# Semaphore waits that an engine has already made are left out, and the steps stand in another order: eight graph layers, eight cores

### What does this kernel compute?

```python
# x (128 graphs, 128 nodes, 128 features), adj (128, 128)
h = jnp.maximum(_layernorm(x), 0.0); x = x + _L0_gnn_ref(h, adj, adj, ...)   # gated graph layer
h = jnp.maximum(_layernorm(x), 0.0); x = x + _L1_gnn_ref(h, W, adj, bias)    # diagonal, upper and lower adjacency
h = jnp.maximum(_layernorm(x), 0.0); x = x + _L2_gnn_ref(h, adj, ...)        # two graph convolutions, then LSTMs
h = jnp.maximum(_layernorm(x), 0.0); x = x + _L3_gnn_ref(h, adj, W, a)       # attention over the graph
...
# in _L2_gnn_ref, for p = 1, 2, 3, 4: an LSTM over windows of p nodes, last state put back
for p in range(1, MAX_SKIP + 1):
    nw = Tv // p
    wins = h[:, :nw * p, :].reshape(Bv * nw, p, Hd)
    last = _lstm_last(Wih[p - 1], Whh[p - 1], bih[p - 1], bhh[p - 1], wins)
    idx = jnp.arange(nw) * p + (p - 1)
    h = h.at[:, idx, :].set(last.reshape(Bv, nw, Hd))
```

### Which lines change?

A class `Waits` stands between each of four engines and its `wait_ge`: it remembers, for each semaphore, the highest value that this engine has waited for, and issues a wait only if it asks for a higher one. All starts in `PLAN` are new numbers, and with them the order of the steps on every engine. The last step of the table, out23 of chain 0, stands at 146630 before and at 145612 after. No step is added, taken out or changed. The diff, with two stages of the table:

```diff
--- before.py
+++ after.py
@@ -109,171 +109,171 @@
 PLAN = {
     "pe": {
...
         "last": {
-            "4.0xig": (104993, 99931, 108885, 110518), "4.0xfo": (105701, 100639, 109858, 111510),
-            "4.1rig": (117642, 104089, 112170, 116298), "4.1rfo": (119706, 104541, 112622, 117190),
-            "4.2xig": (121770, 106361, 113978, 118094), "4.2xfo": (122918, 107273, 114686, 120158),
-            "4.2rig": (125189, 107981, 115394, 120866), "4.2rfo": (125641, 108433, 115846, 121318),
-            "4.3rig": (128707, 113074, 118802, 124065), "4.3rfo": (129159, 113526, 119254, 124517),
+            "4.0xig": (104570, 99594, 108098, 110450), "4.0xfo": (105278, 100302, 109922, 111158),
+            "4.1rig": (117090, 103682, 111686, 115766), "4.1rfo": (117534, 104126, 112130, 116646),
+            "4.2xig": (121170, 105806, 113462, 118866), "4.2xfo": (122314, 106871, 114170, 119574),
+            "4.2rig": (123022, 107654, 114878, 120282), "4.2rfo": (124765, 109478, 115322, 120726),
+            "4.3rig": (127668, 112574, 117978, 123584), "4.3rfo": (128112, 113018, 118422, 124103),
...
     "act": {
...
         "last": {
-            "4.0i": (107413, 100840, 110059, 111711), "4.0g": (107662, 101468, 110308, 111960),
-            "4.0o": (110557, 101717, 110806, 115174), "4.0tc": (115627, 102770, 111456, 115423),
-            "4.1i": (118339, 105662, 112821, 117068), "4.1g": (118588, 105911, 113070, 117317),
-            "4.1f": (120653, 106160, 113319, 117841), "4.1o": (120902, 106851, 114223, 118090),
-            "4.1tc": (123491, 107209, 114472, 119951), "4.2i": (126017, 108632, 116072, 121517),
-            "4.2g": (126496, 108881, 116321, 121766), "4.2f": (126745, 109130, 116570, 122015),
-            "4.2o": (126994, 109379, 116819, 122264), "4.2tc": (128017, 112328, 117619, 123287),
-            "4.3i": (129553, 113725, 119453, 124745), "4.3g": (129802, 113974, 119702, 124994),
-            "4.3f": (130051, 114676, 120155, 125243), "4.3o": (130300, 114925, 120404, 125768),
-            "4.3tc": (131101, 115868, 121237, 126292),
+            "4.0i": (108799, 101086, 109677, 111357), "4.0g": (109049, 101336, 109927, 111607),
+            "4.0o": (109299, 101586, 110677, 114281), "4.0tc": (114731, 102390, 110996, 114531),
+            "4.1i": (118025, 104841, 112331, 116411), "4.1g": (119549, 105091, 112581, 117275),
+            "4.1f": (119799, 105341, 112831, 117525), "4.1o": (120049, 106450, 113081, 117775),
+            "4.1tc": (121677, 106805, 114081, 118599), "4.2i": (123863, 108299, 115523, 120927),
+            "4.2g": (124113, 108549, 115773, 121177), "4.2f": (125410, 110177, 116023, 121427),
+            "4.2o": (126646, 110427, 116661, 121877), "4.2tc": (126896, 111864, 117075, 122895),
+            "4.3i": (128313, 113331, 118799, 124363), "4.3g": (128563, 113581, 119049, 124613),
+            "4.3f": (128813, 113831, 119299, 124863), "4.3o": (130095, 114931, 120299, 125660),
+            "4.3tc": (130345, 115181, 120557, 125915),
         },
...
     "dve": {
...
-            "r23": (146436, 140318, 144008, 144639), "out23": (146630, 140512, 144712, 145222),
+            "r23": (145417, 139462, 142948, 143552), "out23": (145612, 139657, 143638, 144154),
...
@@ -285,6 +285,18 @@
              for stage, steps in PLAN[engine].items() for step, starts in steps.items()
              for c, start in enumerate(starts)]
     return [entry[1:] for entry in sorted(order, key=lambda entry: entry[0])]
+
+
+class Waits:
+
+
+    def __init__(self, engine):
+        self.engine, self.met = engine, {}
+
+    def wait_ge(self, semaphore, value):
+        if self.met.get(id(semaphore), 0) < value:
+            self.engine.wait_ge(semaphore, value)
+            self.met[id(semaphore)] = value
 
 
 def graph_layers_kernel(nc, x, graph, gate_cols, rows, sem_gcn_w, wih_t, whh_t, lstm_b, att_w, out):
@@ -507,7 +519,8 @@
                 sp.wait_ge(out_stored[c], 32)
 
         @block.gpsimd
-        def _(pool):
+        def _(engine):
+            pool = Waits(engine)
             g = nc.gpsimd
 
             def scale(c, graphs):
@@ -581,7 +594,8 @@
             run("pool", {"const": const, "front": front, "att": att})
 
         @block.vector
-        def _(dve):
+        def _(engine):
+            dve = Waits(engine)
             v = nc.vector
 
             def stats(src, c, graphs):
@@ -883,7 +897,8 @@
             run("dve", {"const": const, "front": front, "gcn": gcn, "lstm": lstm, "pair": pair, "last": last, "att": att})
 
         @block.scalar
-        def _(act):
+        def _(engine):
+            act = Waits(engine)
             a = nc.scalar.activation
 
             def normed_relus(dst, src, c, graphs):
@@ -1024,7 +1039,8 @@
             run("act", {"const": const, "front": front, "gcn": gcn, "lstm": lstm, "pair": pair, "last": last, "att": att})
 
         @block.tensor
-        def _(pe):
+        def _(engine):
+            pe = Waits(engine)
             mm_ = nc.tensor.matmul
 
             def transposes(dst, src, graphs=range(GB)):
```

More of the change, by code:

```diff
@@ L111 @@
         "const": {
-            "warm1": (1556,), "warm0": (5872,), "colsum": (8528,), "brs": (32747,), "brsW": (34077,),
+            "warm1": (1553,), "warm0": (5528,), "colsum": (7928,), "brs": (32603,), "brsW": (34025,),
         },
         "front": {
-            "outb": (8754, 12007, 16469, 16003), "inb": (9220, 12473, 18265, 17799),
-            "hT": (9725, 12939, 18731, 21239), "in": (10247, 14243, 19171, 23276),
-            "gates": (11111, 15107, 20343, 25291), "out": (13379, 16935, 22412, 31358),
[3 rows of a table removed]
+            "outb": (8150, 12674, 16658, 17122), "inb": (8614, 13138, 18050, 17586),
+            "hT": (9455, 13602, 18514, 22237), "in": (10013, 14038, 18950, 22673),
+            "gates": (10923, 14904, 19816, 26072), "out": (11816, 15800, 20712, 26960),
[3 rows of a table added]
         },
         "gcn": {
-            "q": (38785, 42349, 49573, 60043), "w0": (41650, 44966, 54041, 63407), "w1": (44062, 46715, 56837, 65168),
-            "w2": (47619, 50477, 59139, 68187),
+            "q": (38658, 42554, 50248, 59732), "w0": (41858, 44776, 54476, 63074), "w1": (43888, 46528, 56564, 64832),
+            "w2": (47416, 49360, 58844, 67832),
         },
         "lstm": {
[6 rows of a table removed]
[6 rows of a table added]
         },
         "pair": {
[4 rows of a table removed]
[4 rows of a table added]
         },
         "last": {
[5 rows of a table removed]
[5 rows of a table added]
         },
         "att": {
[5 rows of a table removed]
[5 rows of a table added]
         },
@@ L156 @@
         "const": {
-            "fh0": (800,), "sWH": (19186,), "Wg0H": (28778,), "W2H": (28965,), "W1H": (34252,), "R2H": (43962,),
-            "R3H": (68522,),
+            "fh0": (7690,), "sWH": (19627,), "Wg0H": (25296,), "W2H": (34702,), "W1H": (37882,), "R2H": (38401,),
+            "R3H": (79971,),
         },
         "front": {
[6 rows of a table removed]
[6 rows of a table added]
         },
         "gcn": {
-            "qH": (39888, 43473, 50676, 61876), "hin": (49630, 51580, 60295, 69347),
+            "qH": (39747, 43643, 51337, 61591), "hin": (49565, 50784, 60024, 68921),
         },
         "lstm": {
[7 rows of a table removed]
[7 rows of a table added]
         },
         "pair": {
[4 rows of a table removed]
[4 rows of a table added]
         },
         "last": {
[10 rows of a table removed]
[10 rows of a table added]
         },
         "att": {
[5 rows of a table removed]
[5 rows of a table added]
         },
@@ L207 @@
         "const": {
[L208 to L213, removed]
+            "half": (876,), "warm": (1013,), "identr": (1707,), "fst": (3416,), "fag": (3921,), "fve": (4170,),
+            "ebH": (6712,), "in0": (6920,), "ebL": (7055,), "colsum": (8541,), "rsL": (9022,), "in1": (9341,),
+            "a_in": (9667,), "out0": (9869,), "out1": (10123,), "a_out": (10449,), "dr": (10651,), "biasH": (18477,),
+            "biasL": (18738,), "W3H": (25383,), "bgH": (26749,), "bgL": (30149,), "nbrs": (33337,), "y1c": (40106,),
+            "gb": (40306,), "gbO": (46335,), "gbIF": (52787,), "W4H": (52859,), "w1": (56711,), "w2": (91924,),
+            "maskr": (92126,), "w2r": (92261,), "w1r": (114632,),
         },
         "front": {
[8 rows of a table removed]
[8 rows of a table added]
         },
         "gcn": {
-            "qL": (41167, 44135, 51661, 62621), "y0": (42618, 45934, 55084, 64375),
-            "y1": (46537, 47886, 58008, 66339), "hinL": (52258, 52862, 61051, 69977),
+            "qL": (41040, 44268, 52187, 62341), "y0": (42826, 45728, 55496, 64005),
+            "y1": (46535, 47622, 57658, 65926), "hinL": (50190, 51589, 60784, 69643),
         },
         "lstm": {
[7 rows of a table removed]
[7 rows of a table added]
         },
         "pair": {
[4 rows of a table removed]
[4 rows of a table added]
         },
         "last": {
[8 rows of a table removed]
```

(10 more changed lines are left out.)

### What does the profiler show before the change?

One profiled execution on the slowest core, in us unless ns is written; L12 is line 12 of the kernel. 1 busy time (PEld: TensorE's weight loads), 2 busy tenths in 40 slices (PEclk: granted clock), 3 DMA queues, 4 the chain that ended last, 5 costly groups with the idle time before them and its releaser, 6 DMA issues.

```text
span 152.7 us, 2893 instructions; the slowest of 8 cores (151.5 to 152.7 us)
## 1 busy us (share of the span) xinstructions
PE 142.8 (93%) x904; PEld 118.4 (78%) x904; DVE 134.7 (88%) x457; ACT 117.8 (77%) x319; POOL 33.0 (22%) x56
## 2 busy tenths in 40 slices
PE   5999989999999999999999989989999999889991
PEld 2357655766869968999899979979989999677680
DVE  3657999999998797979999999799897998998993
ACT  3237987989796838987987865755979899999980
POOL 2533363035264934003000000000000033123000
PEclk9999999999999999999999999999999999999997
DMA  3868810000000000000000000000000000000125
GB/s 97 216 151 220 278 56 9 0 0 0 2 0 4 0 0 2 0 4 0 0 0 4 0 2 2 0 4 0 0 0 4 0 0 0 4 2 2 38 81 156
DMA packets 7183, 5.12 MB, mean 33 GB/s; under 512 B 768, under 2 KB 6144, under 8 KB 7168
## 3 DMA queue, kind: packets, MB, share of 16 engines
q1 hardware_dynamic: 7168, 4.94, 12.0%
HBM read 3.89 MB, written 1.05 MB: 32 GB/s over the span
## 4 chain that ended last, share of the span: by engine, by line
PE 54%; ACT 19%; DVE 14%; DMA 5%; SPq 3%; issue 2%; POOL 2%; DVEq 0%; POOLq 0%; ACTq 0%
PE bank L1150 12%; PE bank L1158 11%; PE bank L1152 11%; ACT h L891 7%; DMA xin<-in_x 5%; PE bank L1164 4%; ACT z L956 3%; DVE st L589 3%; PE bank L1108 3%; PE bank L1139 2%; PE bank L1144 2%; PE bank L1117 2%; SPq L484 2%; DVE u L744 2%; ACT z L1018 2%
## 5 line engine op out<-in xcount | busy, mean ns | idle before, releaser
L956 ACT ACTIVATE z<-bank,gb 128x128 f32<-128x128 f32 (+3 forms) x102 | 42.2, 463 | 10.6 <-PE bank L1158 8.9
L515 POOL TENSOR_TENSOR rs<-ve,half 128x4 f32<-128x4 f32 (+1 forms) x17 | 17.1, 1008 | 47.3 <-DVE ve L600 44.1
L1150 PE MATMUL bank<-hH,WihH 128*128 128x256 f32 (+2 forms) x72 | 21.9, 323 | 0.0
L1152 PE MATMUL bank<-hH,WihL 128*128 128x256 f32 (+2 forms) x72 | 20.5, 299 | 0.0
L891 ACT ACTIVATE h<-x,nb,rs 128x128 f32<-128x128 f32 x48 | 19.9, 484 | 0.5 <-POOL nb L519 0.5
L1158 PE MATMUL bank<-hL,WihH 128*128 128x256 f32 (+2 forms) x72 | 17.4, 305 | 0.0
L1150 PEld LDWEIGHTS bank<-hH,WihH 128*128 128x128 f32 x72 | 13.6, 189 | 1.1 <-issue 0.2
L1152 PEld LDWEIGHTS bank<-hH,WihL 128*128 128x128 f32 x72 | 13.6, 189 | 0.6 <-issue 0.2
L1164 PE MATMUL bank<-e,WhhT 128*128 128x128 f32 x96 | 12.5, 277 | 0.2
L1158 PEld LDWEIGHTS bank<-hL,WihH 128*128 128x128 f32 x72 | 11.6, 188 | 1.4 <-DVE hL L779 0.5
L1164 PEld LDWEIGHTS bank<-e,WhhT 128*128 128x128 f32 x96 | 11.6, 191 | 0.6 <-DVE e L819 0.6
(11 more groups left out here) (157 smaller groups left out, 392.2 us busy)
## 6 DMA issues: line engine op xcount, KB each, us to landing
xin<-in_x SPq DMA_DIRECT2D x8, 128.0 KB, 3.6
WihT<-in_wih_t SPq DMA_DIRECT2D x1, 1024.0 KB, 14.7
out<-xin SPq DMA_DIRECT2D x8, 128.0 KB, 2.0
WhhT<-in_whh_t SPq DMA_DIRECT2D x1, 768.0 KB, 12.6
rows_bc<-in_rows SPq DMA_DIRECT2D x1, 320.0 KB, 9.2
mats<-in_sem_gcn_w SPq DMA_DIRECT2D x1, 320.0 KB, 12.4
graph_t<-in_graph SPq DMA_DIRECT2D x1, 256.0 KB, 4.0
attW<-in_att_w SPq DMA_DIRECT2D x1, 64.0 KB, 9.7
```

The lines of the kernel that those rows point to most:

```text
L515: return g.tensor_tensor(rs[c][:, of], ve[c][:, 0, of], half[:, of], ALU.pow)
L956: return a(dst, src, ACT.Tanh, bias=gb[:, p - 1, which:which + 1], scale=(1.0 if which == G else 0.5) * (1.0 if p == 1 else 0.5))
L1150: mm_(dst, high[:, which * P:(which + 1) * P], xH, start=which in opens, stop=False, skip_group_check=True)
L1152: ins = mm_(dst, low[:, which * P:(which + 1) * P], xH, start=False, stop=False, skip_group_check=True)
```

### How fast was the old version?

| | before |
|---|---|
| time, median | 154.24 us |
| the profiled execution's own time | 154.48 us |
| its span on the slowest core | 152.7 us (all cores: 151.5 to 152.7) |
| TensorE busy | 142.8 us, 93% |
| VectorE busy | 134.7 us, 88% |
| ScalarE busy | 117.8 us, 77% |
| GpSimd busy | 33.0 us, 22% |
| chain that ended last | PE 54%, ACT 19%, DVE 14%, DMA 5% |

### Faster or slower?

The edit cost 1.1% of the run time.

The changed kernel is 1.1% slower: 156.06 us (median of 11 runs, 155.68 to 157.57) against 154.18 us for the kernel before (10 runs), a ratio of 1.0113 with a 95% interval of 1.0077 to 1.0148. Every ratio in this document is to the kernel before as it was timed beside the kernel in question; its median was 154.18 us in this round, 154.53 us beside the first four experiments and 154.15 us beside the last two. Executions in which one core had a lower clock and took some per cent longer are in the medians but not in the ratios.

A forecast was written before the change was run, and what follows sets the result against it. The prediction took TensorE to bound the kernel from 60 to 140 us. It took 0.7 us for the new order and 0.1 for the waits from 154.24 us, giving 153.4 us, range 151.6 to 155.0.

The forecast's parts named there:

- TensorE bounds the kernel from 60 to 140 us: TensorE busy 20.00 of 20 us from 60 to 80; ScalarE and VectorE share the limit only from 120 to 140.
- The removed waits: Waits for values an engine has already seen cost only their issue, hidden behind work: 0 to 0.3 us, 0.1 expected.
- two places in the middle of the kernel: TensorE's 4.x "rfo" step after "rig", and ScalarE's "o" gate after "f": repeated waits there were read as hidden.
- the new order can only win back idle time: TensorE has 2.06 us idle from 100 to 140 us; the new order wins a third, 0.7 us.
- The way to a slower kernel that was named: Gates behind another chain's on an in-order queue: a 2.1 us stall on TensorE's path in two places, 158.4 us; over 2% slower 0.05.
- within 2%: Outcome class for the whole kernel, given 0.85, beside 0.10 for faster and 0.05 for slower by over 2%.

The follow-up runs named there:

- the first four experiments: Old order without repeated waits, 153.54 us; new order with all waits, 156.09; changed kernel with windows-of-3 split early, 155.00; with windows-of-2 split early as well, 154.26.
- the last two: Changed kernel with ScalarE's windows-of-3 copy early but GpSimd's subtraction late, 155.77 us; kernel before with that copy's start at 80000 in place of 68522, 155.09 us.

### Why the forecast of a small gain was wrong

The main cause of the measured 1.1% is the new order, not the missing waits, and in it the places of two subtractions on GpSimd, an engine that is busy for 22% of the span. With the new order and all old waits the kernel took 1.0108 of the time before (1.0083 to 1.0133); with the old order and the waits left out 0.9956 (0.9914 to 0.9999). In the changed kernel two subtractions of GpSimd, which split recurrent weights into a high and a low part, overlap in time with a VectorE step that the chains hang on; each overlap is called a meeting here. With the split for windows of 3 put earlier, at 53 us, where VectorE mostly works from PSUM, the kernel took 1.0028 (1.0011 to 1.0046); with the split for windows of 2 moved as well, 0.9992 (0.9972 to 1.0012). So the two meetings are worth 0.85% and 0.36%, together 1.0113 - 0.9992 = 1.2%, 1.9 us, as much as the whole loss. The traces put them at 1.0 and 0.5 us, together 1.5: that is how far all later steps of the changed kernel fall behind those of the kernel with both splits moved. In the traces the last VectorE step of the changed kernel ends 1.65 us later than in the kernel before (151.42 us for 149.77): 1.5 us from the meetings, 0.5 us more in the attention, and 0.35 us won in other places. Letting GpSimd's subtraction run at 83.3 us again, without ScalarE's copy there, brought 1.0108 back, and moving the subtraction and that copy into the same place in the kernel before cost 0.6%.

What happens in each: VectorE's cast of 128x512 took 1.39 us in place of 0.43 while GpSimd subtracted, and its subtraction of 128x504 took 1.89 in place of 0.85. VectorE is close to full there even without the meetings (19.04 and 18.95 of 20 us busy between 60 and 80 and between 80 and 100 us, with both splits moved), the next products need what it makes, and TensorE stood 0.67 us for x3L, the low part of the input for windows of 3, which that subtraction makes. The first delay shrank from 0.96 to 0.5 us within 3 us; the second was passed on in full. After it all chains run late by the same time to the end, and nothing makes it up.

The Trainium skill has a rule for this. Its page "SBUF — State Buffer", section "Who interferes with whom", says that a VectorE instruction with two SBUF inputs contends with a GpSimd instruction that reads SBUF, as one in a 2-port mode does, and that the one that issues first holds the shared pair for its whole length. The traces agree with it for GpSimd's subtractions of 128x512: VectorE's operations with one input in PSUM kept their 0.68 to 0.69 us beside them, the subtraction with two SBUF inputs waited for their end, and where VectorE had begun 0.06 us earlier GpSimd took 1.83 us. They don't agree for a short GpSimd power of 128x4 elements, beside which a VectorE operation with two SBUF inputs kept its 0.68 us. That the cast of 128x512 ran in a 2-port mode isn't shown by any run.

Point by point:

- That TensorE bounds the kernel from 60 to 140 us held in the main: it is busy 20.00 us of 20 between 60 and 80 us in both kernels. That bound says nothing of a VectorE step that feeds TensorE: one that ended 1.0 us later at 85 us delayed the end of the kernel by 1.0 us.
- The removed waits were put at 0 to 0.3 us, 0.1 likely. This may have been low for the old order and wasn't for the new one. In the old order they brought 0.44% of 154.5, 0.7 us, with an interval from 0 to 1.3 us; in the new order, 156.09 us with them and 156.06 without, they brought nothing that can be seen. The term assumed that a wait always ends behind running work, read from two places in the middle of the kernel. In the trace of the old order without the waits, VectorE's step x1 of chain 0 (the end of the first layer) ends 0.40 us earlier (17.51 us for 17.91), and the steps from there to the last VectorE step win another 0.46 us in small pieces. The first 0.40 us are there where VectorE waits for x to be loaded. In five profiled kernels without the waits this step ends at 17.28 to 17.73 us and in three with them at 17.82 to 17.96, but the cores of the kernel before alone spread from 17.16 to 18.52; whether the waits do it is not shown.
- That the new order can only win back idle time, 0.7 us of the 2.06 that TensorE has between 100 and 140 us, is the step that failed. It took the length of every operation as given. An order also decides which operations run at the same time, and two of them got longer by a microsecond (0.43 to 1.39 us and 0.85 to 1.89 us). The gain of 0.7 us did not come either. From the end of x2 of chain 3, where VectorE finishes the last chain's second layer at about 55 us, to x3 of chain 0 at about 136 us, where the last chain enters the attention, the old order without waits takes 80.03 us and the new one, with both meetings taken out, 80.01. TensorE's idle time between 100 and 140 us grew from 2.06 to 2.95 us.
- The way to a slower kernel that was named, a gate's wait of 2.1 us on ScalarE in the wrong place, isn't what happened: ScalarE's longest wait for gate products stayed at 2.1 us and the sum of these waits went from 8.9 to 8.5. The way it did happen, longer operations, was in no term of the sum.
- The range ended at 155.0 us, and 0.05 stood for slower by over 2%. The loss of 1.1% lies inside the "within 2%" that was given 0.85, but the sign and the range were wrong.

The trace of the kernel before had shown the effect, in an operation that held up GpSimd alone, for 0.36 us. Its VectorE timeline at 50 us has the same kind of cast as the one at 61.30 us, 128x512, with GpSimd subtracting until 51.67 us:

```profile
49.15 2.52 POOL L568 TENSOR_TENSOR WihL<-WihT,WihH 128x512 fp32r<-128x512 f32 x2
...
50.45 1.50 DVE L623 CAST WihH<-WihT 128x512 fp32r<-128x512 f32 x1
```

In the changed kernel that cast ran at 54.83 us, clear of GpSimd, in 0.41 us. So the new order did away with a meeting on a step that no chain was waiting for, and made two on steps that the chains hang on.

What stays open: from x3 of chain 0 to the last VectorE step, in the attention, every kernel with the new order takes 14.2 to 14.4 us and every one with the old order 13.8 to 13.9. That 0.5 us is about the 0.36% between the old order without waits (0.9956) and the new one with both meetings taken out (0.9992). Which step of the attention's order does it was not tried.

### What carries over to other kernels?

When a change reorders work, look up what each engine will run beside what, and not only what each must wait for: an operation of GpSimd that nobody needs for 20 us still has to be placed where VectorE works from PSUM or isn't on the chain. Before trusting a duration in a sum, compare the shortest and the longest of the same form in the trace; a cast of 0.43 us that once takes 1.50 has met something, and the row of the other engine at that time says what. When a change has two halves, measure each alone first: here one half, alone, gained 0.4% and the other lost 1.1%. And measure them together as well: the two did not add up, as the whole change lost 1.1% too.

### What did the runs show of the hardware?

- A GpSimd subtraction of 128x512 (float32 in, fp32r out) takes 1.29 us alone (1.26 to 1.30 us over the cores). A VectorE cast of 128x512 from SBUF to SBUF that began 0.6 us after it took 1.39 us for 0.43, and a VectorE subtraction with both inputs in SBUF took 1.88 to 1.89 us for 0.85.
- It goes both ways. The same GpSimd subtraction took 1.48 us when VectorE was in the last 0.3 us of an operation with two SBUF inputs, 1.72 and 1.74 behind longer ones, and 1.83 us when VectorE had begun just ahead of it. For the cast of 128x512 it can be a race. In the trace of the old order without the waits, VectorE's cast near 49 us and one of GpSimd's subtractions began within 0.02 us of each other on all eight cores. On seven of them the cast kept its 0.42 us and the subtraction took 1.54 to 1.56 us; on the eighth the cast took 1.58 us and the subtraction 1.29.
- What GpSimd does matters. Its power of 128x4 elements ran from 57.52 to 58.53 us in the changed kernel, and VectorE's 128x512 operation with two SBUF inputs that began at 57.95 us beside it kept its 0.68 us. A hold for GpSimd's whole instruction, as the rule quoted above would have it, shows only with the subtractions of 128x512.
- Casts differ. The one to x3H (128x504, gathered in phases of 3) kept its 0.62 us beside GpSimd's subtraction in the one place where they overlapped, while the one of 128x512, faster per element at 0.43 us, was held. But GpSimd had been put back there by VectorE, so that the cast may have had the ports first. The page "VectorE: DVE Perf Modes" of the Trainium skill says in "Mode 2×_2P — use both read ports for one tensor" that such a mode reads one tensor through both ports; a cast slower per element and not held would fit one that doesn't use it, but no run here tells the mode.
- A wait of its own in a queue shows as an EVENT_SEMAPHORE of about 0.05 us. With 158 of them less, and the old order kept, the kernel is faster by 0.4% (0.9956, 0.9914 to 0.9999); in the new order no gain is seen.
